# Scaling the cross-attention rows after the readout, in one VectorE operation that also adds the residual

### What does this kernel compute?

```python
x = _layernorm(x + mamba(x))
scores = einsum('bsd,bmd->bsm', x, ctx) / sqrt(512)
scores = where(mask, scores, -1e30)
attn = softmax(scores, axis=-1)
out = where(any(mask), einsum('bsm,bmd->bsd', attn, ctx), 0)
x = _layernorm(x + out)
x = _layernorm(x + mixed(x))
```

### What does the change do?

The probabilities stay unscaled through the transpose and the readout. The readout is a matmul that starts its group by itself; the four residual transposes are gone. A VectorE operation `z2_sum` multiplies the bank's rows by the row factor, adds `x1`, and writes `x2`, in place of which the second norm's statistics and its ScalarE normalisation now read. `probs`, `pT`, `pT_copy` and `readout` come one or two slots sooner, and everything from `z2_stats` on one slot later.

```diff
-FINISH = dict(..., scores=7, max=7, probs=9, rv=9, pn=10,
-              pT=11, pT_copy=11, readout=12, z2_stats=12, z2_mean=13, rstd1=13, z2_shift=15, x2_norm=16, x2T=17,
-              x2T_copy=18, ffn=(19, 20, 21, 22), z3_stats=22, z3_mean=23, rstd2=23, z3_norm=25, store_out=25,
+FINISH = dict(..., scores=7, max=7, probs=8, rv=9,
+              pT=9, pT_copy=10, readout=11, z2_sum=12, z2_stats=13, z2_mean=14, rstd1=14, z2_shift=16, x2_norm=17, x2T=18,
+              x2T_copy=19, ffn=(20, 21, 22, 23), z3_stats=23, z3_mean=24, rstd2=24, z3_norm=26, store_out=26,
               load_ctxT=8, load_ctx=13)
...
-            def normalise_probs(t):
-                act.wait_ge(rv_done, t + 1)
-                nc.scalar.activation(place(t).p, place(t).p, ACT.Copy, scale=rv_sb[:, t:t + 1]).then_inc(pn_ready, 1)
...
             def x2_norm(t):
                 act.wait_ge(nmr_ready, t + 1)
-                nc.scalar.activation(place(t).x2, place(t).back, ACT.Identity, bias=nmr_sb[:, t:t + 1],
+                nc.scalar.activation(place(t).x2, place(t).x2, ACT.Identity, bias=nmr_sb[:, t:t + 1],
                                      scale=rstd_sb[:, t, 1:2]).then_inc(x2_ready, 1)
...
             def p_transpose(t):
-                pe.wait_ge(pn_ready, t + 1)
+                pe.wait_ge(p_ready, t + 1)
...
             def readout(t):
...
-                for c in range(C):
-                    transpose(place(t).back[:, c * P:(c + 1) * P], place(t).x1T[:, c, :], start=c == 0)
                 pe.wait_ge(ctx_loaded[place(t).lane], 16 * (len(in_place(t)) + 1))
-                nc.tensor.matmul(place(t).back, place(t).pT, place(t).ctx, start=False, stop=True, skip_group_check=True
-                                 ).then_inc(z2_ready, 1)
+                nc.tensor.matmul(place(t).back, place(t).pT, place(t).ctx, start=True, stop=True).then_inc(z2_ready, 1)
...
+            def z2_sum(t):
+
+                dve.wait_ge(z2_ready, t + 1)
+                dve.wait_ge(rv_done, t + 1)
+                at_least(dve, x2T_ready, t)
+                nc.vector.scalar_tensor_tensor(place(t).x2, place(t).back, rv_sb[:, t:t + 1], place(t).x1, ALU.mult, ALU.add
+                                               ).then_inc(z2_summed, 1)
+
             def z2_stats(t):
-                dve.wait_ge(z2_ready, t + 1)
-                stats(1, t, place(t).back)
+                dve.wait_ge(z2_summed, t + 1)
+                stats(1, t, place(t).x2)
```

More of the change, by code:

```diff
@@ L74 @@
                softplus_end=7, dT=8, delta_x=8, load_xT=-5, load_x=-3)
-FINISH = dict(z1_stats=0, z1_mean=1, rstd0=1, x1_norm=3, x1T=5, x1T_copy=6, scores=7, max=7, probs=9, rv=9, pn=10,
-              pT=11, pT_copy=11, readout=12, z2_stats=12, z2_mean=13, rstd1=13, z2_shift=15, x2_norm=16, x2T=17,
-              x2T_copy=18, ffn=(19, 20, 21, 22), z3_stats=22, z3_mean=23, rstd2=23, z3_norm=25, store_out=25,
+FINISH = dict(z1_stats=0, z1_mean=1, rstd0=1, x1_norm=3, x1T=5, x1T_copy=6, scores=7, max=7, probs=8, rv=9,
+              pT=9, pT_copy=10, readout=11, z2_sum=12, z2_stats=13, z2_mean=14, rstd1=14, z2_shift=16, x2_norm=17, x2T=18,
+              x2T_copy=19, ffn=(20, 21, 22, 23), z3_stats=23, z3_mean=24, rstd2=24, z3_norm=26, store_out=26,
               load_ctxT=8, load_ctx=13)
@@ L221, in decoder_layer @@
             sem, ("x1_ready", "x1T_ready", "x1T_copied", "scores_ready", "max_done", "nmx_ready", "p_ready"))
-        rs_done, rv_done, pn_ready, pT_ready, pT_copied, z2_ready, nmr_ready, x2_ready = map(
-            sem, ("rs_done", "rv_done", "pn_ready", "pT_ready", "pT_copied", "z2_ready", "nmr_ready", "x2_ready"))
+        rs_done, rv_done, z2_summed, pT_ready, pT_copied, z2_ready, nmr_ready, x2_ready = map(
+            sem, ("rs_done", "rv_done", "z2_summed", "pT_ready", "pT_copied", "z2_ready", "nmr_ready", "x2_ready"))
         x2T_ready, x2T_copied, z3_ready, o_ready = map(sem, ("x2T_ready", "x2T_copied", "z3_ready", "o_ready"))
@@ L483, in _ @@
                     probs(t)
-                for t in finishing(FINISH["pn"], k):
-                    normalise_probs(t)
                 for t in finishing(FINISH["pT_copy"], k):
@@ L813, in _ @@
                     row_factor(t)
+                for t in finishing(FINISH["z2_sum"], k):
+                    z2_sum(t)
                 for t in finishing(FINISH["z2_stats"], k):
```

### What does the profiler show before the change?

The page is one execution under the profiler, slowest core; times in us unless marked ns, Lnnn a source line. Parts: engine busy times, 40 slices in busy tenths (PEclk is TensorE's granted clock), DMA queues, the critical chain, the costliest instruction groups (busy, mean ns, idle before and its releaser), DMA issues.

```text
span 520.0 us, 8817 instructions
## 1 busy us (share of the span) xinstructions
PE 449.2 (86%) x3264; PEld 371.9 (72%) x3264; DVE 409.1 (79%) x573; ACT 403.1 (78%) x758; POOL 364.8 (70%) x330
## 2 busy tenths in 40 slices
PE   3858798999889989898988989998998999988876
PEld 3848798988677777777677776877777677776532
DVE  4267678798888798888888898888879898998733
ACT  1699999898879787877978787887978796877221
POOL 1166688888768686877769786877869697978311
PEclk9989999999999999999999999999999999999989
DMA  5345649471425151331525132241423121210201
GB/s 189 63 163 183 195 140 248 132 140 49 80 77 104 61 122 61 73 92 43 101 82 103 62 103 81 53 89 64 103 70 94 42 81 42 83 52 29 81 21 40
DMA packets 26268, 47.98 MB, mean 92 GB/s; under 512 B 2865, under 2 KB 3249, under 8 KB 26226
## 3 DMA queue, kind: packets, MB, share of 16 engines
q1 hardware_dynamic: 25282, 46.31, 33.1%
q10 hardware_dynamic: 944, 1.11, 0.6%
HBM read 43.09 MB, written 4.33 MB: 91 GB/s over the span
## 4 chain that ended last, share of the span: by engine, by line
PE 44%; DVE 27%; ACT 19%; issue 8%; DMA 3%; POOLq 0%; POOL 0%; ACTq 0%; DVEq 0%
DVE h_sb L784 18%; PE y_ps L492 9%; PE at_ps L625 8%; PE bx_ps L492 7%; ACT prod_sb L403 7%; ACT a_sb L391 5%; PE pj_ps L593 3%; DVE st_sb L718 3%; PE pj_ps L492 2%; PE at_ps L492 2%; PE pj_ps L502 2%; PE pj_ps L505 2%; PE at_ps L610 2%; PE y_ps L625 2%; DVE o_sb L768 2%
## 5 line engine op out<-in xcount | busy, mean ns | idle before, releaser
L348 POOL TENSOR_TENSOR h_sb<-h_sb,C_sb 128x512 f32<-128x512 f32 x256 | 322.9, 1281 | 69.4 <-DVE h_sb L784 68.9
L784 DVE TENSOR_TENSOR_SCAN h_sb<-a_sb,bx_ps 128x512 f32<-128x512 f32 x256 | 304.3, 1208 | 44.7 <-PE bx_ps L492 39.8
L391 ACT ACTIVATE a_sb<-delta_sb,A_sb 128x508 f32<-128x508 f32 (+3 forms) x304 | 189.2, 641 | 0.0
L403 ACT ACTIVATE prod_sb<-dx_sb,BC_sb 128x512 f32<-128x512 f32 x256 | 180.6, 711 | 2.4 <-PE bx_ps L492 2.0
L492 PE MATMUL bx_ps<-ident_sb,prod_sb 128*128 128x128 f32 x1024 | 157.9, 277 | 14.3 <-DVE h_sb L784 11.0
L492 PEld LDWEIGHTS bx_ps<-ident_sb,prod_sb 128*128 128x128 f32 x1024 | 118.6, 141 | 64.3 <-issue 36.3
L492 PE MATMUL y_ps<-ident_sb,h_sb 128*128 128x128 f32 x1024 | 154.0, 273 | 0.0
L492 PEld LDWEIGHTS y_ps<-ident_sb,h_sb 128*128 128x128 f32 x1024 | 120.7, 141 | 1.1 <-issue 1.1
L327 POOL TENSOR_TENSOR rstd_sb<-ve_sb,mhalf_sb 128x1 f32<-128x1 f32 x48 | 26.3, 549 | 65.6 <-DVE ve_sb L724 65.5
L625 PE MATMUL at_ps<-F_sb,x2T_sb 128*128 128x512 f32 x96 | 49.1, 593 | 0.0
L718 DVE BATCH_NORM_STATS2 st_sb<-at_ps 128x6 f32<-128x512 f32 x24 | 16.8, 699 | 21.8 <-PE at_ps L610 20.8
(11 more groups left out here) (127 smaller groups left out, 431.6 us busy)
## 6 DMA issues: line engine op xcount, KB each, us to landing
C_sb<-c_spread SPq DMA_DIRECT2D x13, 1024.0 KB, 8.8
delta_sb<-in_factors SPq DMA_DIRECT2D x32, 256.0 KB, 3.7
xT_in<-in_xT SPq DMA_DIRECT2D x16, 256.0 KB, 8.7
x_in<-in_x SPq DMA_DIRECT2D x16, 256.0 KB, 3.0
ctxT_in<-in_ctxT SPq DMA_DIRECT2D x14, 256.0 KB, 2.7
ctx_in<-in_ctx SPq DMA_DIRECT2D x14, 256.0 KB, 2.6
out<-o_sb SPq DMA_DIRECT2D x14, 256.0 KB, 2.0
C_sb<-c_spread SPq DMA_DIRECT2D x2, 768.0 KB, 7.3
```

Of the source, the lines that this page charges most:

```text
L348: nc.gpsimd.tensor_tensor(h, h, C_sb[:, v.i % 2, v.n, :], ALU.mult).then_inc(hc_ready, 1)
L391: nc.scalar.activation(a_sb[:, g % RA, 0:n, r, 1:], delta_sb[:, c, lanes(i)[0]:lanes(i)[-1] + 1, 1:], ACT.Exp, scale=A_sb[:, c, s:s + 1]). ...
L403: nc.scalar.activation(prod_sb[:, n % RP, r, :], dx_sb[:, j % IT, :], ACT.Copy, scale=BC_sb[:, j, s:s + 1]).then_inc(prod_ready, 1)
L784: nc.vector.tensor_tensor_scan(h_sb[:, k % RH, :], flat(a_sb[:, v.group % RA, v.n, :, :]), bx_ps[:, k % 2, :], 0.0, ALU.mult, ALU.add).the ...
```

### How long did it take before?

| what | value |
|---|---|
| time, median of 3 | 523.03 us |
| the profiled execution | 521.86 us, its span 520.0 us |
| TensorE matmul busy | 449.2 us (86%) |
| VectorE busy | 409.1 us (79%) |
| ScalarE busy | 403.1 us (78%) |
| GpSimd busy | 364.8 us (70%) |
| granted TensorE clock, mean | 0.993 |
| chain that ended last | TensorE 44%, VectorE 27%, ScalarE 19%, issue 8% |

### What was predicted before the run?

The prediction took TensorE to bound the steady part. 5 us from fewer transposes and about 2 us at the last tile made 523.0 - 7 = 516 us, range 507 to 526.

### Faster or slower?

Run time went up by 3.0%.

The changed kernel took 538.5 us (median of 4 runs, 536.64 to 539.05) against 522.52 us before (median of 4, 521.84 to 523.51): ratio 1.0298, 95% interval 1.0266 to 1.0330, so 16 us slower. The profiled execution took 538.87 us, its span is 537.1 us.

What follows compares the result with a forecast made beforehand.

Steps and rivals of the forecast that it cites:

- TensorE sets the pace, so four transposes less are worth 0.44 us a tile: Steady part, TensorE busy 270.18 of 300 us: removing four transposes saves 0.63 us busy time a tile, 0.44 counted.
- the 7 us that the prediction counted as gained: Whole kernel: 5 us from fewer transposes where TensorE is the limit, plus about 2 us at the last tile.
- the price of the added operation: One added VectorE operation reading the bank, like the 665 ns one of line 700 or longer, say 0.75 us.
- VectorE can bear the sum: VectorE's readout wait, 2.0 us a tile, shrinks with the readout issued a slot ahead, so it can bear 0.75 us.
- The early transpose brings the last tile's second statistics forward by 2 us: Last tile: early transpose, less the added 0.75 us, brings the statistics at 505.47 us forward by about 2 us.
- If the two stops cost 0.45 us a tile and the sum 0.75 us, it ends at 530 us: Rival, new slot order: loses 1.2 us on each of 12 tiles less 7 us gained, some 530 us; slower 0.24.

### Why was the prediction wrong?

The prediction was 516 us, faster with a chance of 0.64; the kernel took 538.5 us, slower by 3.0%. The main cause of the outcome is the new order of slots, by two stops: TensorE stood 1.54 us before each readout until the previous tile's last normalisation had freed the bank, and VectorE stood 1.69 us before the third statistics for a feed-forward matmul that stood behind the next tile's scores. With the readout one slot later and the last feed-forward matmul one slot earlier, and nothing else altered, the changed kernel took 522.25 us.

A period is the time from one tile's output store to the next. The steady part has nine of them; in the three behind these no input projection runs any more.

- **"TensorE sets the pace, so four transposes less are worth 0.44 us a tile."** With the stops out the period was 29.25 us for 29.62 us before, 0.37 us less, which is near the 0.44 us; but several other operations had moved too, and no run took out the transposes alone, so that they won it isn't shown. With the new arithmetic in exactly the slots of the kernel before, the four transposes were gone as well and the period grew to 30.06 us. And the 7 us that the prediction counted as gained didn't show in the whole: without the stops the kernel was level with before (ratio 1.0021, interval 0.9995 to 1.0047). What was right is the price of the added operation: the sum took 725 ns where 0.75 us had been said. The Trainium skill ("PSUM — Partial Sum Buffer", The four PSUM rules) names the two ways that this change swaps: a starting value other than zero goes through TensorE, or is added after the bank is read out. Both ways ran here: the first was 0.63 us of TensorE busy time a tile, the second 0.725 us of VectorE.
- **"VectorE can bear the sum."** True in the steady part of the changed kernel, where VectorE's wait for the readout did go: with the sum left out the period was 30.30 us for 30.29 us. The whole kernel went from 538.5 to 534.8 us, won at the start and at the end. It may not be true everywhere: with the new arithmetic in exactly the slots of the kernel before, VectorE still waited 1.64 us for the readout, the sum and the statistics came right behind that, and the kernel took 529.1 us.
- **"The early transpose brings the last tile's second statistics forward by 2 us."** Wrong. From the end of the last scan to those statistics it was 21.4 us before (484.08 to 505.47 us) and 22.4 us after (500.16 to 522.57 us). The readout did come sooner, at 517.77 us or 17.6 us behind the last scan (before: 503.53 us, 19.45 us behind it), but VectorE came late. The sum stands in its list behind another tile's last normalisation, which ended at 521.20 us, and then it waited another 0.59 us for the x2 transposes of the tile before (the `x2T_ready` wait in `z2_sum`), though the last tile writes another `x2` buffer than that tile:

```profile
516.80 0.27 PE L486 MATMUL y_ps<-ident_sb,delta_sb 128*128 128x128 f32 x1
...
517.77 1.02 PE L602 MATMUL y_ps<-delta_sb 128*128 128x512 f32 x2
...
520.39 0.81 DVE L767 TENSOR_SCALAR delta_sb<-y_ps,mv_sb,rstd_sb 128x512 f32<-128x512 f32 x1 [0.30 <-POOL rstd_sb L327]
...
520.99 0.66 PE L486 MATMUL y_ps<-ident_sb,x_sb 128*128 128x128 f32 x4 [2.19 <-ACT x_sb L421]
...
521.79 0.75 DVE L748 SCALAR_TENSOR_TENSOR delta_sb<-y_ps,rv_sb,delta_sb 128x512 f32<-128x512 f32 x1 [0.59 <-PE y_ps L486]
```

- **"If the two stops cost 0.45 us a tile and the sum 0.75 us, it ends at 530 us", with a chance of 0.24.** This is the step that failed. The mechanism was named, both halves of it, and then priced low and left out of the sum. The two stops, 3.2 us of standing still a tile on two engines, together cost 30.29 - 29.25 = 1.04 us a tile in the period, more than twice the 0.45 us. On top came what follows them: the clock drops behind the stop (1.68 us each, twice), and more in the periods without projections (80.98 us, against 78.47 us with both stops taken out). The sum was to be the larger part of the price, and was none of it in the steady part. That the last feed-forward matmul comes behind 1.1 us of scores in the slot in which VectorE waits for it, and that the readout follows the bank's release by one slot where it was three, are both to be read from the slot tables alone; how long the stops are is not. The prediction counted operations in its sum, and treated the slots as a risk.

What stays open: why leaving both stops out gives no gain over before in the whole, although the period is shorter. The three periods without projections are 2.1 us longer together, and the first store comes 1.5 us later; no run took them apart. The profile of that kernel has a granted clock of 0.50 from about 23 to 33 us, where the kernel before has it at the start from 35.5 to 39 us alone; whether this is why the first store comes later is not shown.

### What carries over to other kernels?

In a program in which every engine runs a fixed list, moving an operation by one slot is a change of its own; for every moved step write down what frees its buffer and what stands before its producer in that engine's list, and put those waits in the sum. Here a bank that was released and refilled one slot apart stopped the engine that fills it, and two or three slots did not. An operation added to an engine which waits elsewhere anyway can be free, as the sum was in the steady part. Whether it stays free depends on the slots around it: the same arithmetic had a period of 30.06 us in the old slots and 29.25 us with both stops out.

### What did the runs show of the hardware?

A stop of TensorE of 1.54 us was followed by a granted clock of 0.50 for some 3.4 us in two of the nine steady periods, and by no drop in the other seven, which had the same stop. Without that stop (the changed kernel with the readout one slot later, or with all operations in the slots of the kernel before) no drop fell in the nine steady periods, though those kernels had some earlier and at the end. At the low clock the next transposes started 0.86 us behind a group of four (210.78 and 211.64 us) in place of 0.44. The Trainium skill ("TensorE: Matmul & The Clock Gate", A second HAM failure mode: psum-queue depth-cycling) tells of a kernel whose clock goes up and down with short idle times between groups of matmuls; by that rule the drops would follow from the stops, and the trace agrees for two of the stops only, with 1.68 us a drop.
